# DLRM interaction tower on one core: preparation of the layers' weights dealt over steps 1 to 8, partly moved from VectorE to ScalarE

## Chip, cores, metric

One core of one Trainium2 chip. The metric is the device time of the whole program in microseconds (us), the median of the runs shown.

## What is computed

512 samples. 26 embedding rows of 64 numbers each are gathered per sample from 26 tables, projected, normalized, mixed to 32 vectors, and normalized again; with one vector from the dense features that makes 33 vectors of 128 numbers. The products of all pairs go through a linear layer with a layer norm, of which the first 384 outputs are kept, and a three-layer network follows.

```python
x = layer_norm(dense_t @ Wd.T, gd, bd)
y = layer_norm(jnp.einsum('bnd,ed->bne', sparse_t, Ws), gs, bs)
y = jnp.einsum('bne,pn->bep', y, Wsi)
y = layer_norm(y, gsi, bsi)
y = jnp.swapaxes(y, 1, 2)
T = jnp.concatenate([x[:, None, :], y], axis=1)
Z = jnp.einsum('bnd,bmd->bnm', T, T)
Zflat = Z[:, TRIL_I, TRIL_J]                  # 528 pairs
out = layer_norm(Zflat @ Wl.T, gl, bl)        # Wl: 512 x 528
z = out * mask                                # first 384
h = jnp.concatenate([z, r_dense_t], axis=1)
h = jnp.maximum(h @ W_top1 + b_top1, 0.0)
h = jnp.maximum(h @ W_top2 + b_top2, 0.0)
y = h @ W_top3
```

## The kernel before

The batch is 4 blocks of 128 samples, a block is 4 units of 32, so there are 16 steps, one unit each (`step(t)`, t from 0 to 15). Everything is float32. GpSimd issues 104 indirect DMAs (L253) that gather the table rows into `g_sb`, 26 per block, all ahead of any other work of its own. SyncE issues the loads: small weights first, then `wl` (L222) when the 4th slot has been gathered, `w1` (L224) and `w2` (L226) later; behind them the copies from `Zs` to `Zt` that lay the pair products of a block on partitions.

Each engine runs its own program, written out by hand in the order in which it is to execute, and the engines are coupled by semaphores only. Nothing is reordered by a scheduler. In step t:

- ScalarE copies U from psU (`keep_u`, L557) and the transposed rows of the next unit (`rows_out`, L544), squares B (L563), writes x into T (L578), takes the roots (`deviation_a` L551, `deviation_b` L569), and copies the four quarters of the last unit's pair products Zs from psZ (`keep_z`, L591). Extras stand at the end of the step.
- TensorE runs `mix` (L295, from scaled `g_sb` into psU), the transposes of the next unit (L269), `project` (L307, U into psB), `norms` (L280, psG), `inner` of the unit before (L322, psZ), and extras.
- VectorE adds the bias to B (`add_b`, L759), works on the norms of the next unit (L730, L737, L740, L745) and scales its rows (`scale_a`, L752), sums the squares (L766), and normalizes B into T (L771, L777). Extras stand at the start and at the end.

`mix(t)` needs `scale_a(t)`, which VectorE does in step t - 1; `keep_u(t)` needs `mix(t)`; `project(t)` needs `keep_u(t)`; `add_b(t)` needs `project(t)`. This is one loop over the three engines.

From step 6 on (`LINEAR = BU + 2`) the linear layer and the network of block b = 0, 1, 2 run among the steps (`late`), with j = 0 to 3 for the four steps of a block: `linear(b, ...)` (L338) from step 6, `layer1(b)` in step 8, `scale_h1(b)` and `add_hd(b)` in step 9. The last block runs behind the steps.

The weights of the linear layer and of the first layer need preparation before that, and this is what the change touches:

- `wl_g`: each of 5 pieces (`CW`) of 128 x 512 of `wl_sb`, minus its row mean, times `gg`. VectorE sums all of `wl_sb` (L957) and scales the sums (L959) in step 1, and does the 5 pieces (L963) in step 2.
- the shift: TensorE multiplies `am` with `wl_sb` into psW (`shift_part`, L461, 5 products, each two passes in float32) in step 1; VectorE takes their mean (L928 to L932) at the start of step 2; ScalarE writes the result over the first rows of `wl_g` (L657) in step 3, behind `rows_out`.
- `w1_g`: 3 pieces (`KZ`) of 128 x 512, times a column (L693), on ScalarE at the end of step 2.
- the bias: TensorE multiplies `w1_sb` with `bl_c` into psH (`bias_part`, L452, 12 products with one column, two passes each) in step 2; VectorE adds the layer's bias to it (L936) at the start of step 3, and ScalarE adds it to the 4 pieces of `hd` (L700), one at the end of each of steps 4 to 7.

Of the kernel before, what the change touches and what calls it, by code (L numbers as in the profile page):

```python
# [7 lines left out]
ALU = mybir.AluOpType  # L8
# [60 lines left out]
def tower(nc, table, ids, small, rows, bs_rows, dense, wl, w1, w2, out):  # L69
    with ExitStack() as ctx:  # L70
# [43 lines left out]
        wl_mean = sb("wl_mean", [P, CW])  # L114
# [147 lines left out]
        def _(pe):  # L262
# [99 lines left out]
            def layer1(b):  # L362
# [5 lines left out]
                if b == 0:  # L368
                    pe.wait_ge(w1_ready, 1)
# [86 lines left out]
            def shift_part():  # L456
                pe.wait_ge(am_ready, 1)
                pe.wait_ge(hd_ready, 3)
                pe.wait_ge(d_wl, 16)
                for jj in range(CW):  # L460
                    mm = pe.matmul(psW[0:NA, :], am[0:KL, jj, :], wl_sb[0:KL, jj, :], start=(jj == 0),  # L461
                                   stop=(jj == CW - 1))
                mm.then_inc(m_done, 1)
# [35 lines left out]
            def step(t):  # L499
# [16 lines left out]
                if t == 1:  # L516
                    x_sum()
                    shift_part()
                if t == 2:
                    bias_part()  # L520
# [17 lines left out]
        def _(act):  # L538
# [105 lines left out]
            def step(t):  # L644
# [9 lines left out]
                if t == 3:  # L654
                    act.wait_ge(m_shift, 1)
                    act.wait_ge(wl_scaled, 1)
                    act.activation(wl_g[0:NA, 0, :], psW[0:NA, :], ACT.Identity, bias=m_off[0:NA, :],  # L657
                                   scale=g_i[0:NA, :]).then_inc(m_kept, 1)
# [31 lines left out]
                if t == 2:  # L690
                    act.wait_ge(d_w1, 16)
                    for k in range(KZ):
                        last = act.activation(w1_g[:, k, :], w1_sb[:, k, :], ACT.Copy, scale=gl_c[:, k:k + 1])  # L693
                    last.then_inc(w1_ready, 1)
                if 4 <= t < 4 + K1:
                    f = t - 4
# [28 lines left out]
        def _(dve):  # L725
# [192 lines left out]
            def step(t):  # L918
# [7 lines left out]
                if t == 2:  # L926
# [7 lines left out]
                if t == 3:  # L934
# [20 lines left out]
                if t == 1:  # L955
                    dve.wait_ge(d_wl, 16)
                    dve.tensor_reduce(wl_sum[:, :], wl_sb[:, :, :], AX, ALU.add).then_inc(wl_summed, 1)  # L957
                    dve.wait_ge(wl_summed, 1)
                    dve.tensor_scalar(wl_mean[:, :], wl_sum[:, :], 1.0 / FLIN, None, ALU.mult).then_inc(wl_summed, 1)  # L959
                if t == 2:  # L960
                    dve.wait_ge(wl_summed, 2)
                    for jj in range(CW):
# [92 lines left out]
```

## Time and profile before

| | |
|---|---|
| median of 3 runs | 295.26 us (293.95 to 298.0) |
| profiled execution, its own time | 296.26 us |
| its span, first to last instruction | 294.4 us |
| mean granted TensorE clock | 0.762 |
| busy: TensorE matmuls | 151.6 us (51%) |
| busy: VectorE | 133.9 us (45%) |
| busy: ScalarE | 101.9 us (35%) |
| busy: GpSimd | 100.7 us (34%) |

The shares are means over a first half, in which the rows are gathered, and a second, in which the steps run one behind the other. A row of a timeline gives the start in us from the start of the span, the duration in us, engine and line, operation, output and input, the number of instructions merged into the row, and in brackets the idle time of the engine ahead of it with what ended it. Instructions of one engine overlap a little at their ends.

### The profile page before, as it was taken

Reading aid. Unit: us, or ns where it says so; the run is one execution under the profiler, and the core shown is the slowest. Engines: PE = TensorE matmul, PEld = TensorE weight load, DVE = VectorE, ACT = ScalarE, POOL = GpSimd, SP = SyncE. Lnnn points to the kernel's source line nnn. Section 1 sums busy time; section 2 is a strip of 40 time slices with the busy share of each in tenths; the row PEclk is TensorE's granted clock in tenths of the full one; section 3 lists DMA queues with packets and bytes.
Section 4 is the critical chain, followed back from the end, with each engine's and each line's share of the span. In section 5 each row is a group of like instructions: output and inputs, shape, how many; then the busy total and the mean of one; then the engine's idle time right before and its main releaser. Section 6 shows DMA issues by size and latency. Waiting matters only on the chain.

```text
span 294.4 us, 4637 instructions
## 1 busy us (share of the span) xinstructions
PE 151.6 (51%) x1819; PEld 114.5 (39%) x1819; DVE 133.9 (45%) x299; ACT 101.9 (35%) x230; POOL 100.7 (34%) x111
## 2 busy tenths in 40 slices
PE   0743304000215000300069995569898998898797
PEld 0623103000012000300032764437776777776696
DVE  4850203000000003200039778768989789978533
ACT  2020001000000100000024676767777767776522
POOL 2777777777777777773000000000000000000100
PEclk9995755555557555555558869979999999999999
DMA  7352331111111111110000000110002000100000
GB/s 197 99 205 60 101 98 23 27 27 27 27 26 26 24 26 27 27 27 18 0 2 0 3 0 2 24 22 2 3 3 46 0 2 2 40 9 24 22 2 0
DMA packets 6259, 9.59 MB, mean 33 GB/s; under 512 B 2687, under 2 KB 3794, under 8 KB 6110
## 3 DMA queue, kind: packets, MB, share of 16 engines
q0 software_dynamic: 3392, 3.45, 6.0%
q1 hardware_dynamic: 2488, 5.08, 5.6%
q10 hardware_dynamic: 358, 0.77, 1.1%
q8 instruction: 14, 0.23, 0.3%
q14 instruction: 7, 0.06, 0.1%
HBM read 8.01 MB, written 0.00 MB: 27 GB/s over the span
## 4 chain that ended last, share of the span: by engine, by line
issue 30%; PE 24%; another core or an unknown queue 18%; DVE 12%; ACT 12%; DMA 3%; SPq 1%; ACTq 0%; DVEq 0%
ACT Zs L591 6%; PE psB L307 5%; DVE B L759 3%; PE psW L338 3%; DVE qA L737 2%; DMA small_sb<-in_small 2%; PE psU L295 2%; DVE prod L730 2%; ACT U L557 2%; PE psW L461 2%; ACT sdB L569 1%; PE psG L280 1%; PE psZ L322 1%; DVE ssB L766 1%
## 5 line engine op out<-in xcount | busy, mean ns | idle before, releaser
L253 POOL DMA_INDIRECT g_sb<-in_table,row_id x104 | 99.2, 954 | 31.7 <-issue 31.4
L759 DVE TENSOR_TENSOR B<-psB,bias 128x512 f32<-128x512 f32 x32 | 20.7, 686 | 96.6 <-issue 49.7
L307 PE MATMUL psB<-U,ws_g 64*128 64x512 f32 x64 | 21.6, 756 | 62.7 <-ACT U L557 33.4
L295 PE MATMUL psU<-wsi_x,g_sb 128*128 128x192 f32 (+4 forms) x128 | 24.9, 345 | 47.8 <-issue 39.6
L210 POOL DMA_DIRECT2D Zt<-Zs x2 | 1.1, 550 | 140.3 <-ACT Zs L591 140.3
L295 PEld LDWEIGHTS psU<-wsi_x,g_sb 128*128 128x128 f32 x128 | 22.4, 218 | 51.8 <-issue 42.9
L591 ACT ACTIVATE Zs<-psZ 32x264 f32<-32x264 f32 x60 | 37.0, 617 | 1.3 <-PE psZ L322 0.2
L307 PEld LDWEIGHTS psB<-U,ws_g 64*128 64x128 f32 x64 | 5.6, 215 | 67.1 <-ACT U L557 37.4
L563 ACT ACTIVATE sqB<-B 128x512 f32<-128x512 f32 x32 | 19.7, 631 | 31.3 <-DVE B L759 31.3
L280 PEld LDWEIGHTS psG<-gram,sT 128*128 128x128 f32 x104 | 14.8, 217 | 31.6 <-issue 18.9
L280 PE MATMUL psG<-gram,sT 128*128 128x128 f32 x104 | 18.2, 320 | 17.1 <-issue 14.4
L557 ACT ACTIVATE U<-psU 128x512 f32<-128x512 f32 x16 | 9.5, 596 | 45.0 <-remote 40.1
L730 DVE TENSOR_TENSOR prod<-psG,g_sb 128x384 f32<-128x384 f32 (+1 forms) x16 | 9.3, 582 | 29.4 <-issue 15.4
L777 DVE TENSOR_TENSOR T<-B,rB 128x512 f32<-128x512 f32 x32 | 22.1, 692 | 1.1
L766 DVE TENSOR_REDUCE ssB<-sqB 128x16 f32<-128x512 f32 x32 | 21.6, 678 | 0.1
L338 PE MATMUL psW<-Zt,wl_g 127*128 127x128 f32 x120 | 14.8, 278 | 0.0
L544 ACT ACTIVATE sT<-psT 128x384 f32<-128x384 f32 (+1 forms) x16 | 8.3, 516 | 18.1 <-remote 12.1
L338 PEld LDWEIGHTS psW<-Zt,wl_g 127*128 127x128 f32 x120 | 13.9, 192 | 0.9 <-issue 0.8
L551 ACT ACTIVATE sdA<-qA,eps_c 128x6 f32<-128x6 f32 (+1 forms) x16 | 4.8, 300 | 24.4 <-issue 16.0
L322 PE MATMUL psZ<-T 128*32 128x33 f32 x960 | 11.8, 201 | 0.0
L322 PEld LDWEIGHTS psZ<-T 128*32 128x32 f32 x960 | 10.1, 112 | 1.9 <-issue 0.2
L269 PE MATMUL psT<-small_sb,g_sb 128*128 128x128 f32 x52 | 9.9, 311 | 0.0
(131 smaller groups left out, 218.3 us busy)
## 6 DMA issues: line engine op xcount, KB each, us to landing
g_sb<-in_table,row_id POOLq DMA_INDIRECT x104
wl_sb<-in_wl SPq DMA_DIRECT2D x1, 1280.0 KB
w_sb<-in_w SPq DMA_DIRECT2D x2, 512.0 KB
w_sb<-in_w SPq DMA_DIRECT2D x1, 768.0 KB
small_sb<-in_small SPq DMA_DIRECT2D x1, 615.5 KB, 6.2
dense_sb<-in_dense ACTq DMA_DIRECT2D x1, 512.0 KB, 3.5
Zt<-Zs SPq DMA_DIRECT2D x3, 80.0 KB
Zt<-Zs SPq DMA_DIRECT2D x3, 70.0 KB
```

Source lines behind the costliest of these rows:

```text
L253: pool.indirect_dma_start(g_sb[:, k, h * DSP:(h + 1) * DSP], None, table, bass.IndirectOffsetOnAxis(row_id[:, 2 * k + h:2 * k + h + 1], 0) ...
L280: mm = pe.matmul(psG[:, n * P:(n + 1) * P], sT[:, u % 2, n * P:(n + 1) * P], gram[:, :], start=True, stop=True)
L295: mm = pe.matmul(psU[:, (lo - US * j) * PROJ:(hi - US * j) * PROJ], g_sb[:, SLOTS * b + c, :], wsi_x[:, c, lo - s0:hi - s0, :], start=(n = ...
L307: pe.matmul(psB[h][:, :], ws_g[h * DSP:(h + 1) * DSP, :], U[h * DSP:(h + 1) * DSP, u % 2, :], start=True, stop=True).then_inc(B_done, 1)
L322: mm = pe.matmul(bank[gq * PROJ:(gq + 1) * PROJ, n * COLS:(n + 1) * COLS], T[:, u % 2, h, s, 2:2 + PROJ], T[:, u % 2, h, s, 0:COLS], start ...
L338: mm = pe.matmul(psW[:, f * BS:(f + 1) * BS], wl_g[0:KL, jj, f * P:(f + 1) * P], Zt[0:KL, b, :, jj, :], start=(jj == 0), stop=(jj == CW - 1))
L557: act.activation(U[:, u % 2, :], psU[:, :], ACT.Copy).then_inc(U_ready, 1)
L563: act.activation(sqB[:, h, :], B[:, h, :], ACT.Square).then_inc(B_squared, 1)
L591: act.activation(to, product, ACT.Copy).then_inc(Z_kept, 1)
L759: dve.tensor_tensor(B[:, h, :].rearrange("p (s j) -> p s j", j=PROJ), psB[h][:, :].rearrange("p (s j) -> p s j", j=PROJ), bias[:, :].rearr ...
L766: dve.tensor_reduce(ssB[:, h, :], sqB[:, h, :].rearrange("p (s j) -> p s j", j=PROJ), AX, ALU.add).then_inc(B_summed, 1)
L777: dve.tensor_tensor(T[:, u % 2, h, :, 2:], B[:, h, :].rearrange("p (s j) -> p s j", j=PROJ), rB[:, h, :].rearrange("p (s o) -> p s o", o=1 ...
```

## The change

Five edits, all in the order of the hand-written programs or in who does what:

- the sums of `wl` go from VectorE (one reduction of all 5 pieces, step 1) to ScalarE: five Identity activations with a summing output, two at the end of step 1, three at the end of step 2. Their main output goes to `wl_g` and is written over later.
- one VectorE instruction at the end of step 3 makes `wl_off` = -sum / 512 x `gg`; the five scalings of `wl` go from VectorE (step 2) to ScalarE, as `gg` x `wl` + `wl_off`, three at the end of step 4 and two at the end of step 5.
- `w1_g` goes from ScalarE (step 2) to VectorE, one piece at the end of each of steps 4, 5 and 6.
- the shift product is cut in two: two of its five products in step 1, three in step 2. VectorE's work on it goes to the start of step 3, and ScalarE's copy into `wl_g` from the middle of step 3 to the end of step 5.
- the bias product goes from step 2 to step 3, VectorE's addition from step 3 to step 4, and the four additions to `hd` from the ends of steps 4 to 7 to those of steps 5 to 8.

```diff
@@ -366,7 +366,7 @@
                 else:
                     pe.wait_ge(h1_scaled, b)
                 if b == 0:
-                    pe.wait_ge(w1_ready, 1)
+                    pe.wait_ge(w1_ready, KZ)
                 for f in range(K1):
                     mm = top1(b, f, psH[:, f * BS:(f + 1) * BS])
                 mm.then_inc(h1_done, 1)
@@ -453,14 +453,16 @@
                                        start=(k == 0), stop=(k == KZ - 1))
                 mm.then_inc(bz_done, 1)
 
-            def shift_part():
-                pe.wait_ge(am_ready, 1)
-                pe.wait_ge(hd_ready, 3)
-                pe.wait_ge(d_wl, 16)
-                for jj in range(CW):
+            def shift_part(lo, hi):
+                if lo == 0:
+                    pe.wait_ge(am_ready, 1)
+                    pe.wait_ge(hd_ready, 3)
+                    pe.wait_ge(d_wl, 16)
+                for jj in range(lo, hi):
                     mm = pe.matmul(psW[0:NA, :], am[0:KL, jj, :], wl_sb[0:KL, jj, :], start=(jj == 0),
                                    stop=(jj == CW - 1))
-                mm.then_inc(m_done, 1)
+                if hi == CW:
+                    mm.then_inc(m_done, 1)
 
             def x_part():
                 pe.wait_ge(x_col, 1)
@@ -515,8 +517,10 @@
                     dense_part(3)
                 if t == 1:
                     x_sum()
-                    shift_part()
+                    shift_part(0, 2)
                 if t == 2:
+                    shift_part(2, CW)
+                if t == 3:
                     bias_part()
                 if late and j == 0:
                     linear(b, 0, EARLY)
@@ -651,11 +655,6 @@
                 keep_u(t)
                 if t + 1 < UNITS:
                     rows_out(t + 1)
-                if t == 3:
-                    act.wait_ge(m_shift, 1)
-                    act.wait_ge(wl_scaled, 1)
-                    act.activation(wl_g[0:NA, 0, :], psW[0:NA, :], ACT.Identity, bias=m_off[0:NA, :],
-                                   scale=g_i[0:NA, :]).then_inc(m_kept, 1)
                 if late and j == 3:
                     relu1(b)
                 squares_b(t, 0)
@@ -687,13 +686,23 @@
                     act.activation(Zt[EXTRA:EXTRA + 2, :, :, 0, :],
                                    psH[EXTRA:EXTRA + 2, :].rearrange("p (b h s) -> p b h s", b=BLOCKS, h=2),
                                    ACT.Identity, bias=one_row[EXTRA:EXTRA + 2, :]).then_inc(x1_ready, 1)
-                if t == 2:
-                    act.wait_ge(d_w1, 16)
-                    for k in range(KZ):
-                        last = act.activation(w1_g[:, k, :], w1_sb[:, k, :], ACT.Copy, scale=gl_c[:, k:k + 1])
-                    last.then_inc(w1_ready, 1)
-                if 4 <= t < 4 + K1:
-                    f = t - 4
+                if t == 1:
+                    act.wait_ge(d_wl, 16)
+                for jj in {1: (0, 1), 2: (2, 3, 4)}.get(t, ()):
+                    act.activation(wl_g[:, jj, :], wl_sb[:, jj, :], ACT.Identity,
+                                   accum_out=wl_sum[:, jj:jj + 1]).then_inc(wl_summed, 1)
+                if t == 4:
+                    act.wait_ge(w_prep, 7)
+                for jj in {4: (0, 1, 2), 5: (3, 4)}.get(t, ()):
+                    act.activation(wl_g[:, jj, :], wl_sb[:, jj, :], ACT.Identity, bias=wl_off[:, jj:jj + 1],
+                                   scale=gg[:, jj:jj + 1]).then_inc(wl_scaled, 1)
+                if t == 5:
+                    act.wait_ge(m_shift, 1)
+                    act.wait_ge(wl_scaled, CW)
+                    act.activation(wl_g[0:NA, 0, :], psW[0:NA, :], ACT.Identity, bias=m_off[0:NA, :],
+                                   scale=g_i[0:NA, :]).then_inc(m_kept, 1)
+                if 5 <= t < 5 + K1:
+                    f = t - 5
                     if f == 0:
                         act.wait_ge(hd_ready, K1)
                         act.wait_ge(bz_ready, 1)
@@ -923,7 +932,7 @@
                 if late and j == 3:
                     scale_h1(b)
                     add_hd(b)
-                if t == 2:
+                if t == 3:
                     dve.wait_ge(m_done, 1)
                     dve.bn_stats(mstat[0:NA, :], psW[0:NA, :]).then_inc(m_prep, 1)
                     dve.wait_ge(m_prep, 1)
@@ -931,7 +940,7 @@
                     dve.wait_ge(m_prep, 2)
                     dve.tensor_scalar(m_off[0:NA, :], mmv[0:NA, 0:1], -1.0, g_i[0:NA, :], ALU.mult,
                                       ALU.mult).then_inc(m_shift, 1)
-                if t == 3:
+                if t == 4:
                     dve.wait_ge(bz_done, 1)
                     dve.tensor_tensor(b1_z[:, :], psH[:, 0:K1], b1_c, ALU.add).then_inc(bz_ready, 1)
                 if late and j == 0 and b:
@@ -952,17 +961,15 @@
                 norm_b(t, 1)
                 if late and j == 1:
                     keep_zT(b)
-                if t == 1:
-                    dve.wait_ge(d_wl, 16)
-                    dve.tensor_reduce(wl_sum[:, :], wl_sb[:, :, :], AX, ALU.add).then_inc(wl_summed, 1)
-                    dve.wait_ge(wl_summed, 1)
-                    dve.tensor_scalar(wl_mean[:, :], wl_sum[:, :], 1.0 / FLIN, None, ALU.mult).then_inc(wl_summed, 1)
-                if t == 2:
-                    dve.wait_ge(wl_summed, 2)
-                    for jj in range(CW):
-                        last = dve.tensor_scalar(wl_g[:, jj, :], wl_sb[:, jj, :], wl_mean[:, jj:jj + 1],
-                                                 gg[:, jj:jj + 1], ALU.subtract, ALU.mult)
-                    last.then_inc(wl_scaled, 1)
+                if t == 3:
+                    dve.wait_ge(wl_summed, CW)
+                    dve.scalar_tensor_tensor(out=wl_off[:, :], in0=wl_sum[:, :], scalar=-1.0 / FLIN, in1=gg[:, :],
+                                             op0=ALU.mult, op1=ALU.mult).then_inc(w_prep, 1)
+                if 4 <= t < 4 + KZ:
+                    k = t - 4
+                    if k == 0:
+                        dve.wait_ge(d_w1, 16)
+                    dve.tensor_scalar(w1_g[:, k, :], w1_sb[:, k, :], gl_c[:, k:k + 1], None, ALU.mult).then_inc(w1_ready, 1)
 
             for t in range(UNITS):
                 step(t)
```

TensorE, end of step 1 (psH: the column sums of x; psW with `am`: the shift product; psU: the mix of step 2), before with -, after with +:

```order
 L322 MATMUL psZ<-T 32x33 x32
-L474 MATMUL psH<-xT,ones 2x512
-L461 MATMUL psW<-wl_sb,am 34x512 x5
+L476 MATMUL psH<-xT,ones 2x512
+L462 MATMUL psW<-wl_sb,am 34x512 x2
 L295 MATMUL psU<-wsi_x,g_sb 128x96
 L295 MATMUL psU<-wsi_x,g_sb 128x192 x2
```

Three of the five shift products have left the place ahead of the mix of step 2.

TensorE, end of step 3 (psH with `w_sb`: the bias product; psU: the mix of step 4):

```order
 L280 MATMUL psG<-gram,sT 128x128 x4
 L322 MATMUL psZ<-T 32x33 x32
+L452 MATMUL psH<-small_sb,w_sb 128x1 x12
 L295 MATMUL psU<-wsi_x,g_sb 128x160
 L295 MATMUL psU<-wsi_x,g_sb 128x192 x2
```

The twelve bias products now stand ahead of the mix of step 4; in step 2, where they were, the other three shift products stand.

ScalarE, from the last root of step 5 to the start of step 6, before:

```order
L569 ACTIVATE sdB<-ssB,eps_c 128x16
L591 ACTIVATE Zs<-psZ 32x8x33
L700 ACTIVATE hd<-hd,b_z 128x512
L557 ACTIVATE U<-psU 128x512
L544 ACTIVATE sT<-psT 128x384
```

The same place after:

```order
L573 ACTIVATE sdB<-ssB,eps_c 128x16
L595 ACTIVATE Zs<-psZ 32x8x33
L697 ACTIVATE wl_g<-wl_sb,wl_off,gg 128x512 x2
L702 ACTIVATE wl_g<-psW,m_off,small_sb 34x512
L709 ACTIVATE hd<-hd,b_z 128x512
L561 ACTIVATE U<-psU 128x512
L548 ACTIVATE sT<-psT 128x384
```

Between the last Zs copy and the next copy of U there were one instruction and are now four; at the end of step 4 there was one and are three.

## Rows read from the trace of the kernel before

**Rows 1.** Page, busy tenths in 40 slices of 7.36 us, ScalarE and GpSimd.
```profile
ACT  2020001000000100000024676767777767776522
POOL 2777777777777777773000000000000000000100
```
**Rows 2.** Timeline of ScalarE, copies of U: start, us, what, idle before.
```profile
162.50 0.60 ACT L557 ACTIVATE U<-psU 128x512 f32<-128x512 f32 x1 [4.08 <-PE psU L295]
...
171.91 0.60 ACT L557 ACTIVATE U<-psU 128x512 f32<-128x512 f32 x1 [0.43 <-PE psU L295]
...
180.53 0.60 ACT L557 ACTIVATE U<-psU 128x512 f32<-128x512 f32 x1
...
188.33 0.60 ACT L557 ACTIVATE U<-psU 128x512 f32<-128x512 f32 x1
...
196.12 0.60 ACT L557 ACTIVATE U<-psU 128x512 f32<-128x512 f32 x1
...
204.67 0.60 ACT L557 ACTIVATE U<-psU 128x512 f32<-128x512 f32 x1
```

**Rows 3.** Timeline of ScalarE, steps 1 to 4, around the preparation.
```profile
157.74 0.68 ACT L687 ACTIVATE Zt<-psH,small_sb 2x512 f32<-2x512 f32 x1
...
169.59 1.90 ACT L693 ACTIVATE w_g<-w_sb,small_sb 128x512 f32<-128x512 f32 x3
...
173.26 0.76 ACT L657 ACTIVATE wl_g<-psW,m_off,small_sb 34x512 f32<-34x512 f32 x1
...
184.92 0.30 ACT L551 ACTIVATE sdA<-qA,eps_c 128x6 f32<-128x6 f32 x1 [0.47 <-DVE qA L740]
...
187.63 0.67 ACT L700 ACTIVATE hd<-hd,b_z 128x512 f32<-128x512 f32 x1
```

**Rows 4.** Timeline of VectorE, steps 1 to 4.
```profile
151.27 1.29 DVE L759 TENSOR_TENSOR B<-psB,bias 128x512 f32<-128x512 f32 x2 [31.45 <-remote]
...
158.37 2.81 DVE L957 TENSOR_REDUCE wl_sum<-wl_sb 128x5 f32<-128x2560 f32 x1
...
164.31 1.29 DVE L759 TENSOR_TENSOR B<-psB,bias 128x512 f32<-128x512 f32 x2 [1.88 <-PE psB L307]
...
170.43 2.37 DVE L963 TENSOR_SCALAR wl_g<-wl_sb,wl_mean,gg 128x512 f32<-128x512 f32 x5
...
174.67 1.29 DVE L759 TENSOR_TENSOR B<-psB,bias 128x512 f32<-128x512 f32 x2 [1.81 <-PE psB L307]
...
182.34 1.29 DVE L759 TENSOR_TENSOR B<-psB,bias 128x512 f32<-128x512 f32 x2 [1.05 <-PE psB L307]
```

**Rows 5.** Timeline of TensorE, steps 1 to 6.
```profile
156.08 5.09 PE L461 MATMUL psW<-wl_sb,am 127*34 127x512 f32 x10
...
165.08 0.77 PE L322 MATMUL psZ<-T 128*32 128x33 f32 x64
165.77 3.65 PE L452 MATMUL psH<-small_sb,w_sb 128*128 128x1 f32 x24
169.29 2.59 PE L295 MATMUL psU<-wsi_x,g_sb 128*128 128x64 f32 x8
...
186.21 1.33 PE L295 MATMUL psU<-wsi_x,g_sb 128*128 128x128 f32 x8 [2.35 <-DVE g_sb L752]
...
188.98 1.13 PE L307 MATMUL psB<-U,ws_g 64*128 64x512 f32 x4 [1.10 <-ACT U L557]
...
196.77 1.87 PE L307 MATMUL psB<-U,ws_g 64*128 64x512 f32 x4 [0.42 <-ACT U L557]
```

**Rows 6.** Windows: busy us of each engine, then PEclk, DMA share, GB/s.
```profile
156.00:158.00 2.00, 2.00 (x4) 0.48 (x4) 1.93 (x6) 1.93 (x5) 0.00 (x0) 0.66 0.00 0
166.00:168.00 2.00, 2.00 (x18) 2.00 (x18) 1.90 (x6) 1.51 (x6) 0.00 (x0) 0.90 0.00 0
168.00:170.00 2.00, 2.00 (x10) 2.00 (x11) 1.93 (x6) 1.95 (x5) 0.00 (x0) 0.50 0.01 4
...
194.00:196.00 2.00, 1.99 (x11) 1.93 (x11) 1.93 (x5) 1.95 (x5) 0.00 (x0) 0.72 0.07 15
```

More of the change, by code:

```diff
@@ L113, in tower @@
         wl_sum = sb("wl_sum", [P, CW])
-        wl_mean = sb("wl_mean", [P, CW])
+        wl_off = sb("wl_off", [P, CW])
         mstat = sb("mstat", [P, 6])
```

## Prediction

> **What bounds the kernel now.** I read the slices first, then the copy of U that opens every step, then what each engine waits for around it. The slices [rows 1] show two halves. Up to about 147 us GpSimd issues gathers and ScalarE is nearly idle; from there on ScalarE is busy six to seven tenths of the time and GpSimd not at all. VectorE's first addition after that comes at 151.27 us, after 31.45 us without work [rows 4]. Everything ahead of it, on all engines, is the same code in both kernels, because the first edited instruction stands at the end of step 1. So I leave these 151 us alone and look at what follows.
>
> From there the starts of the copy of U are a clock of the steps [rows 2]: 162.50, 171.91, 180.53, 188.33, 196.12, 204.67 us, so steps 2 to 6 take 9.41, 8.62, 7.80, 7.79 and 8.55 us. Steps 4 and 5 are plain ones, with one scaling of hd behind them. In step 4 the addition to B starts 1.81 us after U's copy (182.34 against 180.53) [rows 2, 4]. The hd scaling starts at 187.63, behind the last Zs copy, and the next copy of U at 188.33 [rows 2, 3], and neither row shows idle time before it. TensorE's mix, which that copy reads, had run from 186.21 for 1.33 us, to 187.54 [rows 5]. So ScalarE is the last to arrive at the end of a plain step: 7.10 us after U's copy it can take a first extra instruction, and each extra there moves the whole loop by its own spacing, 0.70 us for this form less the gap that the copy would have anyway.
>
> The longer steps 1 and 2 have another bound. U(2) waited 4.08 us for the mix in psU [rows 2], which stood behind the ten passes of the shift product (156.08, 5.09 us) [rows 5]. In step 2 the 24 passes of the bias product ran 165.77 to 169.42 and the mix behind them 169.29 to 171.88 [rows 5], just where U(3) starts (171.91). In step 3 the projection ran at half clock.
>
> VectorE is not that bound. Its sum over wl (2.81 us) is in step 1 and its five scalings (2.37 us) are in step 2, and still the additions behind them, at 164.31 and 174.67, waited 1.88 and 1.81 us for psB [rows 4]. Taking this work from VectorE is worth nothing by itself.
>
> **The change part by part, on the profiled execution (296.26 us, span 294.4).**
>
> Step 1. Six of the ten shift passes go. The granted clock was 0.66 in 156 to 158 us [rows 6]: it went from 1.2 to 2.4 GHz about 1.3 us in, so the passes took 0.85 and then 0.43 us. Four end at 156.08 + 1.3 + 2.5 x 0.43 = 158.5, and the mix of 1.33 us ends at 159.8. ScalarE adds two sums behind the Zt copy, which starts at 157.74 and lasts 0.68 us [rows 3]; the nearest row, three copies with a scale operand in 1.90 us [rows 3], gives 0.63 each, so they end at about 159.6. U(2) starts at 159.85 instead of 162.50: 2.65 us gained.
>
> Step 2. The bias product goes and six shift passes come, 2.6 us at full clock. With the Z products ending 3.35 us after U (165.85 against 162.50) [rows 2, 5] they end at +5.95 and the mix at +7.3. ScalarE now does three sums where it had three scalings of w1, at the same place, +7.09 (169.59 against 162.50), and ends at 7.09 + 1.90 = +8.98. That is the step: 0.43 us gained.
>
> The price of a sum is not shown, as no ScalarE instruction in this trace has a summing output. The bounds are 0.63 us as for a copy, and 0.63 + 0.3 us, as if each carried a small instruction of its own as long as the 0.30 us root beside it [rows 3]. Below 0.63 nothing speaks for it: 512 elements must still pass. I take 0.63, the nearest row; the other end costs 0.3 in step 1 and 0.9 in step 2, 1.2 us in all.
>
> Step 3. The bias product now stands here. Its 3.65 us [rows 5] were 1.8 us at 2.4 GHz and the rest at 1.2 (the clock was 0.90 in 166 to 168 and 0.50 in 168 to 170 [rows 6]); all fast would be 2.7 us, all slow 5.4. It starts 3.7 us after U (3.35 and about 0.3 for a fourth gathered slot). What TensorE did before the clock fell was the Z products and these one-column products; what comes here is the same work in the same order, so I take the same fall: 3.7 + 3.65 + 2.45 for a mix at 1.2 GHz (it began when the bias product's 3.65 us were over, at 169.42, and ended at 171.88 [rows 5]) = 9.8 us, against 8.62. That is 1.2 us lost. All fast it would be 3.7 + 2.7 + 1.33 = 7.75, 0.9 gained. The three short VectorE instructions on psW go from the start of step 2 to that of step 3 and their reader comes later; in both places they lie in the wait for psB, of which 1.88 us were left behind them [rows 4].
>
> Step 4. Two more ScalarE instructions at the end: three scalings of wl in place of one of hd, 2 x 0.70 = 1.4 us. Low clock carried over from step 3 makes the projection 1.87 instead of 1.13 us [rows 5], 0.75 more. Sum 9.95 against 7.80: 2.15 lost.
>
> Step 5. Two scalings of wl, the shift copy from psW and hd, where there was hd alone. The shift copy was 0.76 us at 173.26 and stood ahead of the squares, where ScalarE then waited anyway; now it stands where ScalarE is last. Three extras at 0.70, plus 0.2 because it waits for a semaphore that ScalarE itself raises in the instruction before (estimate, a guess between nothing and one small instruction of 0.30) = 2.3 lost, step 10.1.
>
> Steps 4 to 6 on VectorE: one scaling of w1 each, 2.37 / 5 = 0.47 us, inside the wait of 1 to 2 us for psB: nothing. Step 6 and 7: one hd scaling before and after, nothing. Step 8: the fourth hd scaling, which was in step 7; 0.5 lost there, because step 8 had none, and the ones of steps 4 to 7 become 5 to 8, which is already counted. No DMA is moved, and SyncE's and GpSimd's queues are the same.
>
> Sum: -2.65 - 0.43 + 1.2 + 2.15 + 2.3 + 0.5 = +3.1 us. The profiled execution would be 299.3. It lay 1.0 above the median of 295.26, so the forecast for the median is 298.3 us.
>
> **A rule of the Trainium skill that speaks against this change.** On this trace VectorE scales 128x512 in 0.47 us and ScalarE in 0.63 us [rows 3, 4]. The Trainium skill, page "ScalarE: Activation LUTs", section "Rules for kernel authors", says to give plain adds and multiplies to VectorE rather than to ScalarE. The trace agrees, 0.47 against 0.63. The same page, section "What ACT_TABLE_LOAD costs", prices each per-partition operand of an ACTIVATE at about 93 ns; by it a scaling with bias and scale would be some 0.09 us dearer than hd's with one operand, and five of them 0.45 us on top of my sum.
>
> **The rivals.**
>
> A, no fall of the clock in step 3. For it: the fall depends on what lies in front, and the other one (0.72 in 194 to 196 [rows 6]) came while the mix ran behind idle time, so placement matters. Against it: the same products are now followed by a longer idle time of TensorE. Step 3 takes 7.75, step 4 has no slow projection: 3.1 - 2.05 - 0.75 = +0.3 us, 295.6.
>
> B, VectorE was the hidden bound. Then the removed 2.81 + 2.37 us of it count fully beside the shorter product and the ScalarE extras are hidden by later waits: 2.65 + 0.43 + 5.18 = 8.3 us gained at most, 287.0. Against it: VectorE waits 1.8 us for psB behind each of the two [rows 4].
>
> C, slower than before by more than a measurement can leave open: the clock stays at 1.2 GHz from step 3 through step 6, because the extras leave TensorE idle for 1.4 to 2.3 us more in steps 4 and 5. Against it: the fall in 166 to 168 was over by the time of step 4's projection, as the 1.13 us of a projection at full clock are there again in steps 4 and 5 [rows 5]. The price: the rest of the bias product (5.4 - 3.65 = 1.75), slow Z and G products ahead of it (about 1, an estimate: as much as the mix's 2.45 less 1.33), and in steps 4 and 5 0.75 for the projection and about 0.7 for the norms' products (estimate, the same ratio on a shorter run), of which 0.75 is counted already. 3.1 + 2.75 + 2.9 - 0.75 = +8.0, 303.3. It passes +5.9 us once two of the three steps stay low.
>
> D, summing outputs are dear: +1.2 on the forecast, 299.5.
>
> **How the numbers follow.** Forecast with the fall 0.45 (D inside it as its upper part), A 0.40, C 0.09, B 0.03, the rest (between A and B) 0.03. About 2% (5.9 us) is what a measurement of this kernel can tell from no change. Faster by over 2%: B, 0.03. Slower by over 2%: C less its milder half, and the top of D with a second fall, 0.08 (301.2 is the bound). Within 2%: 0.89. The range leaves out B, most of C and little else: A's 295.6 less 2 us for the spread of the runs (293.95 to 298.0) gives 293.5; D's 299.5 with one more slow projection (0.75) and 1.5 us of that spread gives 301.8.
>
> **What would show it.** Right: U(2) about 2.6 us earlier after the restart of VectorE; steps 4 and 5 at 9 to 10 us with ScalarE working without a gap from the last Zs copy to U's copy; the five sums at about 0.63 us; additions still waiting for psB in steps 4 to 6. Wrong: steps 4 and 5 below 8.5 us, or ScalarE idle ahead of U's copy there; sums above 0.9 us; a bias product of 2.7 us and full clock from 157 us on (A); VectorE's addition following its own work without a wait (B); granted clock 0.5 over three steps (C); or a restart of VectorE that is not near 151 us, which would mean that the first half is not fixed as I assumed.

## The result

The changed kernel takes 297.54 us (median of 31 runs, 295.9 to 302.42) against 294.85 us (31 runs, 292.13 to 298.0): ratio 1.0098, 95% interval 1.0078 to 1.0119. It is slower by 2.7 us by the medians and by 2.9 us by the ratio. The forecast was 298.3 us: a change of +3.1 us, worked out on the profiled execution (296.26 us) and put on the median of 295.26 us.

The copies of U of the changed kernel, in the timeline of ScalarE, answer to [rows 2]:

```profile
157.47 0.60 ACT L561 ACTIVATE U<-psU 128x512 f32<-128x512 f32 x1 [0.64 <-PE psU L295]
...
175.60 0.60 ACT L561 ACTIVATE U<-psU 128x512 f32<-128x512 f32 x1 [0.79 <-PE psU L295]
...
185.85 0.60 ACT L561 ACTIVATE U<-psU 128x512 f32<-128x512 f32 x1
...
195.79 0.58 ACT L561 ACTIVATE U<-psU 128x512 f32<-128x512 f32 x1
...
205.90 0.60 ACT L561 ACTIVATE U<-psU 128x512 f32<-128x512 f32 x1 [1.01 <-PE psU L295]
```

Step 2 starts at 157.47 us instead of 162.50. U(t) stands for the copy of U of step t. The lengths of the steps stand in the table, each the distance of two such starts (rows not shown here included), for the two kernels and for the experiments told below. From U(9) to the end of the span it is 73.6 us in the kernel before, 73.6 in the changed one, and 73.7 in the fastest version (e8), so the whole difference lies ahead of step 9.

| us | U(2) at | step 2 | 3 | 4 | 5 | 6 | 7 | 8 | steps 2 to 8 |
|---|---|---|---|---|---|---|---|---|---|
| before | 162.50 | 9.41 | 8.62 | 7.80 | 7.79 | 8.55 | 8.82 | 7.31 | 58.30 |
| changed | 157.47 | 9.06 | 9.07 | 10.25 | 9.94 | 10.11 | 8.82 | 7.81 | 65.06 |
| e1, TensorE's part | 158.63 | 9.03 | 9.02 | 7.94 | 7.79 | 9.61 | 8.83 | 7.32 | 59.54 |
| e7, shift whole | 161.45 | 9.05 | 7.71 | 10.24 | 9.95 | 10.04 | 8.83 | 7.80 | 63.62 |
| e2, four at the ends | 159.94 | 9.35 | 8.68 | 9.03 | 9.19 | 7.81 | 8.83 | 7.33 | 60.22 |
| e3, four in the gaps | 161.32 | 9.04 | 9.84 | 8.48 | 7.79 | 7.82 | 8.81 | 7.33 | 59.11 |
| e9, more on VectorE | 160.72 | 9.03 | 9.07 | 9.02 | 8.23 | 7.81 | 8.80 | 7.32 | 59.28 |
| e4, ScalarE's work in the gaps | 158.17 | 9.07 | 11.91 | 7.32 | 7.31 | 9.96 | 8.33 | 7.31 | 61.21 |
| e5, filler | 160.22 | 9.05 | 10.52 | 9.30 | 9.95 | 7.79 | 8.81 | 7.79 | 63.21 |
| e6, all in the gaps | 158.84 | 8.88 | 7.82 | 9.12 | 9.07 | 7.78 | 8.33 | 7.31 | 58.31 |
| e8, all in the gaps, and filler | 158.25 | 7.41 | 7.66 | 7.31 | 7.33 | 7.40 | 8.33 | 7.33 | 52.77 |

Each line is one execution, and the clock of TensorE falls in other places in each; a single step's length is to be read with that in mind. The profiled executions of e4, e5 and e6 lay 3.4, 2.9 and 2.4 us above the medians of their kernels and that of e2 1.9 us below, so their lines stand on the slow and on the fast side.

The ends of steps 2, 4 and 5 on ScalarE (timeline) answer to [rows 3]:

```profile
164.57 0.62 ACT L692 ACTIVATE wl_g<-wl_sb 128x512 f32<-128x512 f32 x1
165.10 0.18 ACT L692 ACTIVATION_READ_ACCUMULATOR wl_g<-wl_sb 128x1 f32 x1
165.19 0.61 ACT L692 ACTIVATE wl_g<-wl_sb 128x512 f32<-128x512 f32 x1
...
183.65 2.17 ACT L697 ACTIVATE wl_g<-wl_sb,wl_off,gg 128x512 f32<-128x512 f32 x3
...
192.93 1.48 ACT L697 ACTIVATE wl_g<-wl_sb,wl_off,gg 128x512 f32<-128x512 f32 x2
194.50 0.78 ACT L702 ACTIVATE wl_g<-psW,m_off,small_sb 34x512 f32<-34x512 f32 x1
195.18 0.71 ACT L709 ACTIVATE hd<-hd,b_z 128x512 f32<-128x512 f32 x1
```

The sums come in pairs: an ACTIVATE and an ACTIVATION_READ_ACCUMULATOR of 0.18 us that starts 0.09 us before the ACTIVATE ends. The next sum starts 0.62 us after the first, about as a copy would (0.63). The three scalings of step 4 take 2.17 us, and U's copy follows at 185.85, 2.20 us after their start; in step 5 the four extras fill 192.93 to 195.79. No idle time stands ahead of the copies of U that end steps 4 and 5: ScalarE is last.

VectorE's additions (timeline) answer to [rows 4]:

```profile
83.12 0.69 DVE L768 TENSOR_TENSOR B<-psB,bias 128x512 f32<-128x512 f32 x1 [41.20 <-issue]
...
152.81 0.25 DVE L780 RECIPROCAL rB<-sdB 128x16 f32<-128x16 f32 x1 [44.07 <-ACT sdB L573]
...
178.36 1.29 DVE L768 TENSOR_TENSOR B<-psB,bias 128x512 f32<-128x512 f32 x2 [2.64 <-PE psB L307]
...
184.47 0.48 DVE L972 TENSOR_SCALAR w_g<-w_sb,small_sb 128x512 f32<-128x512 f32 x1
...
198.53 1.29 DVE L768 TENSOR_TENSOR B<-psB,bias 128x512 f32<-128x512 f32 x2 [4.29 <-PE psB L307]
```

The first addition of step 1 stood at 83.12 us here and not at 151.27, and after 44.07 us without work VectorE went on at 152.81 us with the normalization at the end of step 1. So the two executions entered the second half at different points of step 1. In steps 4 to 6 VectorE waits for psB ahead of its additions, longer than before: up to 4.29 us in step 6. Its w1 scalings (0.48 us, as at 184.47) disappear in these waits.

TensorE (timeline) answers to [rows 5]:

```profile
153.71 2.43 PE L462 MATMUL psW<-wl_sb,am 127*34 127x512 f32 x4
156.07 1.36 PE L295 MATMUL psU<-wsi_x,g_sb 128*128 128x96 f32 x8
...
168.24 1.90 PE L280 MATMUL psG<-gram,sT 128*128 128x128 f32 x8
...
171.10 3.19 PE L452 MATMUL psH<-small_sb,w_sb 128*128 128x1 f32 x24
174.16 1.41 PE L295 MATMUL psU<-wsi_x,g_sb 128*128 128x160 f32 x8
...
176.25 2.08 PE L307 MATMUL psB<-U,ws_g 64*128 64x512 f32 x4
...
196.42 2.08 PE L307 MATMUL psB<-U,ws_g 64*128 64x512 f32 x4 [2.50 <-ACT U L561]
...
206.55 1.13 PE L307 MATMUL psB<-U,ws_g 64*128 64x512 f32 x4 [0.25 <-ACT U L561]
```

The four shift passes end at 156.14 and the mix follows at 156.07. In step 3 the norms' products ran slow (1.90 us), the bias product took 3.19 us and the mix 1.41, at full clock again. The projections of step 4 (176.25) and step 6 (196.42) took 2.08 us, against 1.13 and 1.87 in the kernel before. The copy U(7) waited 1.01 us for the mix in psU: at the end of step 6 TensorE was last, not ScalarE. The windows that answer to [rows 6], coarser:

```profile
160.00:170.00 10.00, 8.11 (x96) 4.76 (x94) 7.57 (x17) 7.97 (x20) 0.00 (x0) 0.92 0.01 2
...
190.00:200.00 10.00, 5.97 (x21) 3.85 (x21) 5.40 (x12) 7.08 (x15) 0.00 (x0) 0.62 0.02 3
```

In 190 to 200 us the granted clock was 0.62 of 2.4 GHz: mostly 1.2 GHz. The clock fell while the mix at 191.53 us ran, behind 2.35 us of idle time, and stayed low to about 202 us: over the end of step 5, where ScalarE worked off its four extras and TensorE had nothing to do, and over the projection and the norms' products of step 6.

### The profile page after: what moved, and what is told of

Its sections match the earlier page's. It is cut to its first block, busy times and chain, and to the rows that moved or that the text cites. A ratio compares the mean times of both kernels' runs of the same rounds, so it can differ in the third digit from the quotient of the medians.

```text
span 296.1 us, 4646 instructions
## 1 busy us (share of the span) xinstructions
PE 154.5 (52%) x1819; PEld 116.5 (39%) x1819; DVE 130.5 (44%) x296; ACT 106.9 (36%) x242; POOL 101.2 (34%) x111
## 4 chain that ended last, share of the span: by engine, by line
issue 44%; PE 28%; ACT 12%; DVE 7%; POOL 5%; DMA 3%; SPq 0%; ACTq 0%; DVEq 0%
PE psB L307 7%; ACT Zs L595 6%; POOL g_sb L253 5%; PE psZ L322 4%; PE psW L338 4%; PE psU L295 3%; PE psG L280 3%; DVE B L768 2%; ACT U L561 2%; DVE qA L746 2%; DVE prod L739 2%; DMA ids_sb<-in_ids 1%; ACT sdB L573 1%; PE psH L452 1%; PE psB L358 1%
## 5 line engine op out<-in xcount | busy, mean ns | idle before, releaser
L322 PE MATMUL psZ<-T 128*32 128x33 f32 x960 | 18.7, 207 | 65.2 <-issue 65.2
L322 PEld LDWEIGHTS psZ<-T 128*32 128x32 f32 x960 | 14.3, 117 | 69.9 <-issue 68.5
L307 PE MATMUL psB<-U,ws_g 64*128 64x512 f32 x64 | 20.9, 734 | 37.7 <-issue 27.1
L295 PE MATMUL psU<-wsi_x,g_sb 128*128 128x192 f32 (+4 forms) x128 | 23.8, 335 | 16.0 <-issue 10.7
L295 PEld LDWEIGHTS psU<-wsi_x,g_sb 128*128 128x128 f32 x128 | 21.3, 210 | 20.0 <-issue 13.2
L780 DVE RECIPROCAL rB<-sdB 128x16 f32<-128x16 f32 x32 | 7.8, 244 | 44.4 <-ACT sdB L573 44.4
L338 PE MATMUL psW<-Zt,wl_g 127*128 127x128 f32 x120 | 15.5, 287 | 0.0
L338 PEld LDWEIGHTS psW<-Zt,wl_g 127*128 127x128 f32 x120 | 14.6, 200 | 0.9 <-issue 0.8
```

The source lines that it names most:

```text
L295: mm = pe.matmul(psU[:, (lo - US * j) * PROJ:(hi - US * j) * PROJ], g_sb[:, SLOTS * b + c, :], wsi_x[:, c, lo - s0:hi - s0, :], start=(n = ...
L307: pe.matmul(psB[h][:, :], ws_g[h * DSP:(h + 1) * DSP, :], U[h * DSP:(h + 1) * DSP, u % 2, :], start=True, stop=True).then_inc(B_done, 1)
L322: mm = pe.matmul(bank[gq * PROJ:(gq + 1) * PROJ, n * COLS:(n + 1) * COLS], T[:, u % 2, h, s, 2:2 + PROJ], T[:, u % 2, h, s, 0:COLS], start ...
L338: mm = pe.matmul(psW[:, f * BS:(f + 1) * BS], wl_g[0:KL, jj, f * P:(f + 1) * P], Zt[0:KL, b, :, jj, :], start=(jj == 0), stop=(jj == CW - 1))
```

## Experiments

All ratios are against the kernel before, on the same chip.

**e1: TensorE's part alone.** From the kernel before:

```diff
...
-                    shift_part()
+                    shift_part(0, 2)
                 if t == 2:
+                    shift_part(2, CW)
+                if t == 3:
                     bias_part()
...
-                if t == 2:
+                if t == 3:
                     dve.wait_ge(m_done, 1)
...
-                if t == 3:
+                if t == 4:
                     dve.wait_ge(bz_done, 1)
```

> Before, with only TensorE's part of the change: the shift product in two parts and the bias product in step 3 (VectorE's short work on each one step later); sums, scalings and hd stay where they were. My theory (ScalarE is last at the end of a plain step, TensorE in step 1): step 1 gains 2.65 us, step 2 is then set by ScalarE's three w1 scalings at 8.98 us (gains 0.4), step 3 takes 9.1 us as in the changed kernel (loses 0.5): 2.6 us faster, ratio 0.991. Rival (the loss of the whole change lies in TensorE's part, the bias product and the clock in step 3): not faster, ratio 1.000 or above.

Measured: 293.56 us, ratio 0.9964 (0.9934 to 0.9994). It is faster, so the loss of the whole change is not in TensorE's part, but by 1.1 us and not 2.6; the expected 0.991 lies outside the interval. Steps 2 to 5 of the profiled execution are as expected. Step 6 is not (timeline of TensorE):

```profile
185.26 1.13 PE L307 MATMUL psB<-U,ws_g 64*128 64x512 f32 x4 [1.09 <-ACT U L561]
186.32 0.94 PE L280 MATMUL psG<-gram,sT 128*128 128x128 f32 x6
...
193.06 2.08 PE L307 MATMUL psB<-U,ws_g 64*128 64x512 f32 x4 [0.54 <-ACT U L561]
195.07 1.65 PE L280 MATMUL psG<-gram,sT 128*128 128x128 f32 x6
```

Projection and norms of step 6 took 2.08 and 1.65 us, where those of step 5 (185.26) took 1.13 and 0.94: the clock was at 1.2 GHz for all of both. In the kernel before, the projection of step 6 was slow as well, 1.87 us [rows 5], but the step was 1.1 us shorter. My number had kept step 6 as it was. Whether this is what is missing of the gain, one execution does not show: its span of 291.8 us is 2.6 us below that of the kernel before, whose profiled execution lay above the median.

**e7: the changed kernel with the shift product whole in step 1.**

```diff
-                    shift_part(0, 2)
-                if t == 2:
-                    shift_part(2, CW)
+                    shift_part(0, CW)
```

> The changed kernel with the whole shift product back in step 1. My theory: step 1 loses 2.6 us again and step 2 gains nothing, as ScalarE sets it: 2.6 us on top of the changed kernel's ratio of 1.010, ratio 1.019. Rival (TensorE's work is only moved: what step 1 gained step 2 had lost): no change against the changed kernel, ratio 1.010.

Measured: 299.43 us, ratio 1.0154 (1.0116 to 1.0191). The two parts are worth 1.7 us, with some 1.2 either way; moved work alone (1.010) is excluded. In the table step 2 is as long as in the changed kernel, 9.05 against 9.06, and U(2) is 4 us later. Over all profiled executions here the five with the shift whole in step 1 (before, e2, e3, e9, e7) have U(2) at 161.2 us on average, the six with two parts (changed, e1, e4, e5, e6, e8) at 158.6: 2.6 us apart, as worked out, though single ones scatter by up to 1.6. U(1) stood anywhere between 68 and 150 us; of two executions whose U(1) came at about the same time, the one with two parts has U(2) 1 to 4 us earlier.

**e2 and e3: four more ScalarE instructions, at the ends of steps 4 and 5 or in the gaps ahead of the squares.** From the kernel before; the results go to a scratch tile that nothing reads:

```diff
+                if t in (4, 5):
+                    for n in range(2):
+                        act.activation(xscr[:, n, :], w1_sb[:, n, :], ACT.Copy, scale=gl_c[:, n:n + 1])
```

In e2 these lines stand ahead of the hd scaling, in e3 ahead of `squares_b(t, 0)`.

> Before, plus two ScalarE copies of 128x512 with a scale at the end of steps 4 and 5 (results not used). My theory: each moves the loop by its spacing of 0.63 to 0.70 us, 2.6 to 2.8 us in all, ratio 1.009. Rival (ScalarE is busy 35% of the time, so a little more of it hides): no change, ratio 1.000.

> The same four copies in steps 4 and 5, but ahead of the squares, where ScalarE waits 1.56 us for B. My theory: 2 x 0.63 fits into the wait, ratio 1.000 to 1.001. Rival (more work on ScalarE costs wherever it stands): 2.6 us, ratio 1.009, as at the end.

Measured: e2 297.49 us, ratio 1.0086 (1.0050 to 1.0121); e3 294.59 us, ratio 0.9995 (0.9969 to 1.0022). The same four instructions cost 2.5 us in one place and nothing that can be measured in the other. ScalarE of e2, steps 4 and 5 (timeline):

```profile
185.08 1.29 ACT L698 ACTIVATE xscr<-w_sb,small_sb 128x512 f32<-128x512 f32 x2
...
187.00 0.60 ACT L558 ACTIVATE U<-psU 128x512 f32<-128x512 f32 x1
...
189.54 1.23 ACT L564 ACTIVATE sqB<-B 128x512 f32<-128x512 f32 x2 [1.56 <-DVE B L763]
```

and of e3, step 5:

```profile
189.54 1.33 ACT L664 ACTIVATE xscr<-w_sb,small_sb 128x512 f32<-128x512 f32 x2
191.21 1.23 ACT L564 ACTIVATE sqB<-B 128x512 f32<-128x512 f32 x2 [0.34 <-DVE B L763]
```

In e2 U's copy (187.00) stands directly behind the extras and the hd scaling, and 1.56 us of idle time follow ahead of the squares (189.54). In e3 the same two copies stand in that idle time and leave 0.34 us of it.

**e9: more work on VectorE.** From the kernel before, three scalings ahead of `if t == 2` at the end of the step:

```diff
+                if t in (1, 2):
+                    for n in range(3):
+                        dve.tensor_scalar(xscr[:, n, :], wl_sb[:, n, :], 2.0, None, ALU.mult)
```

> Before, plus three VectorE scalings of 128x512 at the end of step 1 and three at the end of step 2 (results not used), 1.42 us each time behind the sums and the scalings of wl. My theory (VectorE waits 1.88 and 1.81 us for psB behind them): ratio 1.000 to 1.001. Rival B (VectorE is the hidden bound there): 2.8 us, ratio 1.010.

Measured: 295.45 us, ratio 1.0011 (0.9978 to 1.0044). VectorE's timeline:

```profile
158.89 1.09 DVE L963 TENSOR_SCALAR xscr<-wl_sb 128x512 f32<-128x512 f32 x3
...
162.53 1.29 DVE L760 TENSOR_TENSOR B<-psB,bias 128x512 f32<-128x512 f32 x2 [1.51 <-PE psB L308]
...
168.64 1.09 DVE L963 TENSOR_SCALAR xscr<-wl_sb 128x512 f32<-128x512 f32 x3
169.65 2.37 DVE L967 TENSOR_SCALAR wl_g<-wl_sb,wl_mean,gg 128x512 f32<-128x512 f32 x5
...
172.00 1.28 DVE L760 TENSOR_TENSOR B<-psB,bias 128x512 f32<-128x512 f32 x2
```

The three took 1.09 us and not 1.42. Behind those of step 1 VectorE still waited 1.51 us for psB; behind those of step 2 there was nothing left to wait for (172.00 has no idle time), so the room was used up there and hardly more. (The kernel before had 1.81 us left there, but its projection was at half clock; here it was not.) Rival B is out: its 2.8 us, ratio 1.010, lies outside the interval.

**e4: ScalarE's work of the changed kernel in the gaps.** The lines at the end of the step are taken out and these put ahead of `squares_b(t, 0)`:

```diff
...
+                for jj in {4: (0, 1), 5: (2, 3), 6: (4,)}.get(t, ()):
+                    act.activation(wl_g[:, jj, :], wl_sb[:, jj, :], ACT.Identity, bias=wl_off[:, jj:jj + 1],
+                                   scale=gg[:, jj:jj + 1]).then_inc(wl_scaled, 1)
+                if t == 6:
...
+                    act.activation(wl_g[0:NA, 0, :], psW[0:NA, :], ACT.Identity, bias=m_off[0:NA, :],
+                                   scale=g_i[0:NA, :]).then_inc(m_kept, 1)
+                for f in {7: (0, 1), 8: (2, 3)}.get(t, ()):
...
+                    act.activation(hd[:, f, :], hd[:, f, :], ACT.Identity, bias=b1_z[:, f:f + 1]).then_inc(hd_biased, 1)
```

> The changed kernel with ScalarE's scalings of wl, the copy of the shift and the four hd scalings taken from the ends of the steps and put ahead of the squares, at most two per step: wl in steps 4, 5, 6, the shift copy in step 6, hd in steps 7 and 8. My theory: steps 4 to 8 lose all their end instructions (three, four, one, one, one of 0.7 us): 6 to 7 us faster than the changed kernel, ratio about 0.987. Rival (the clock and not ScalarE's place sets steps 4 to 6): at most 1 us from the shorter idle time, ratio 1.006 or more.

Measured: 291.43 us, ratio 0.9883 (0.9838 to 0.9927), some 6 us below the changed kernel and 3.5 below the one before. Steps 4 and 5 take 7.3 us. Its step 3 took 11.91 us, and the timeline of TensorE says why:

```profile
168.95 1.58 PE L280 MATMUL psG<-gram,sT 128*128 128x128 f32 x8
...
171.49 5.28 PE L452 MATMUL psH<-small_sb,w_sb 128*128 128x1 f32 x24
176.64 2.48 PE L295 MATMUL psU<-wsi_x,g_sb 128*128 128x160 f32 x8
```

The clock had fallen on the norms' products (1.58 us instead of 1.16), ahead of the bias product. All of the bias product ran at 1.2 GHz, 5.28 us, and the mix behind it took 2.48. That is the "all slow" end of the prediction's step 3 (5.4 us). Step 6 took 9.96 us here, its projection 2.08 us, although no extra stood at the end of step 5.

**e6: the last three sums in the gaps too, and the bias product in two halves.** From e4 (`bias_part` gets bounds as `shift_part` has, and the sums of `(2, 3)` and `(4,)` stand ahead of the squares):

```diff
-                for jj in {1: (0, 1), 2: (2, 3, 4)}.get(t, ()):
+                    for jj in (0, 1):
...
+                for jj in {2: (2, 3), 3: (4,)}.get(t, ()):
...
-                if t == 3:
-                    bias_part()
+                if t == 3:
+                    bias_part(0, 2)
+                if t == 4:
+                    bias_part(2, K1)
...
-                if t == 4:
+                if t == 5:
                     dve.wait_ge(bz_done, 1)
```

> As e4, and the last three sums ahead of the squares of steps 2 and 3, and the bias product half in step 3 and half in step 4. My theory: step 2 falls from 9.1 to about 7.5 us and step 3 from 9.1 to about 8: 2.5 us faster than e4, ratio about 0.978. Rival: with no work at the ends TensorE's clock falls or the first part of the run takes the gain, ratio equal to that of e4.

Measured: 290.27 us, ratio 0.9826 (0.9790 to 0.9863). My 0.978 lies just below the interval, and the interval overlaps that of e4, so a gain over e4 is not shown. In the profiled execution step 3 took 7.82 us, near the 8 I expected, but step 2 took 8.88 and not 7.5, and steps 4 and 5 took 9.1 us with no instruction at their ends. TensorE's timeline there, and ScalarE's copy U(5):

```profile
176.19 2.07 PE L307 MATMUL psB<-U,ws_g 64*128 64x512 f32 x4
...
182.18 2.45 PE L295 MATMUL psU<-wsi_x,g_sb 128*128 128x128 f32 x8 [0.93 <-DVE g_sb L767]
...
184.66 0.60 ACT L565 ACTIVATE U<-psU 128x512 f32<-128x512 f32 x1 [0.90 <-PE psU L295]
...
185.31 2.08 PE L307 MATMUL psB<-U,ws_g 64*128 64x512 f32 x4
```

Projections of 2.07 and 2.08 us and a mix of 2.45, for which U(5) waited 0.90 us: with ScalarE's work out of the way, TensorE at the slow clock is what is left in this execution.

**e5: filler products in the changed kernel.**

```diff
+            def filler(n):
+                pe.wait_ge(bz_ready, 1)
+                for k in range(n):
+                    pe.matmul(psH[:, :], ones_sb[:, :], dense_sb[:, k % 2, :], start=True, stop=True)
...
+                if t in (5, 6):
+                    filler(t - 4)
                 project(t)
...
+                if t in (4, 5):
+                    filler(2)
```

> The changed kernel with products on TensorE whose result nothing reads, in its idle time: 2 of 128x512 behind the pair products of steps 4 and 5, 1 ahead of the projection of step 5 and 2 ahead of that of step 6. Theory that the low clock costs a part: step 6 ran at 1.2 GHz and took 10.1 us instead of 8.5, step 4 lost 0.75: 2 to 3 us faster than the changed kernel, ratio about 1.001. Rival (the clock is not on the path, as ScalarE is last anyway): no gain, or a loss where a filler stands ahead of a projection, ratio 1.010 or above.

Measured: 295.93 us, ratio 1.0045 (1.0011 to 1.0079), 1.6 us below the changed kernel and less than the 2 to 3 us that I expected, though the rival's 1.010 is excluded. Step 6 took 7.79 us instead of 10.11. That is what the products were meant to do, but one execution does not prove it: e2, e3 and e9 have 7.8 us there without them. A fall in step 3, ahead of the first filler, was there too (10.52 us).

**e8: e6 with filler.** The same products into psT, which is free at that point:

```diff
                 if t == 3:
                     bias_part(0, 2)
+                    filler(1)
                 if t == 4:
                     bias_part(2, K1)
+                    filler(1)
+                if t == 5:
+                    filler(2)
```

> As e6, and products of 128x512 whose result nothing reads behind the bias product of steps 3 and 4 (one each) and behind the pair products of step 5 (two). If the low clock in steps 4 and 5 of e6 (9.1 us each instead of 7.3) hangs on TensorE's idle time there, the clock stays up and it is 2 to 4 us faster than e6, ratio about 0.973. Rival (the fall comes from the one-column products or from chance, and the filler changes nothing or costs its own time): the ratio of e6, 0.983, or above.

Measured: 286.53 us, ratio 0.9719 (0.9690 to 0.9749): 8.3 us faster than the kernel before, and all six runs lie within 286.45 to 288.06. Against e6 it is 3.2 us by the ratios, and the intervals do not touch. The only difference from e6 is the filler, so here the filler is shown to be the cause. Its windows:

```profile
160.00:170.00 10.00, 9.75 (x174) 6.32 (x172) 9.50 (x20) 7.75 (x19) 0.00 (x0) 1.00 0.02 4
170.00:180.00 10.00, 9.34 (x114) 6.57 (x115) 8.75 (x22) 8.89 (x21) 0.00 (x0) 1.00 0.00 0
180.00:190.00 10.00, 8.35 (x102) 4.89 (x102) 8.41 (x20) 9.15 (x19) 0.00 (x0) 1.00 0.16 34
190.00:200.00 10.00, 9.75 (x139) 8.47 (x141) 8.95 (x20) 8.40 (x18) 0.00 (x0) 1.00 0.01 2
```

Granted clock 1.00 from 160 us on, where the changed kernel had 0.92 at first and 0.62 in 190 to 200 us. TensorE's timeline of steps 4 and 5:

```profile
177.95 1.10 PE L471 MATMUL psT<-dense_sb,ones_sb 128*128 128x512 f32 x2
179.01 1.33 PE L295 MATMUL psU<-wsi_x,g_sb 128*128 128x128 f32 x8
...
181.28 1.13 PE L307 MATMUL psB<-U,ws_g 64*128 64x512 f32 x4 [0.61 <-ACT U L573]
...
183.90 1.98 PE L471 MATMUL psT<-dense_sb,ones_sb 128*128 128x512 f32 x4
186.32 1.36 PE L295 MATMUL psU<-wsi_x,g_sb 128*128 128x96 f32 x8 [0.43 <-DVE g_sb L775]
```

The filler (177.95, 183.90) ends as the mix can start or 0.43 us ahead of it, and projection and mix run at full clock. This version beats both kernels.

## Why the forecast came out right, and where its terms did not

**The bound.** Shown. ScalarE is last at the end of a plain step: e2 against e3. VectorE is not the bound: e9. TensorE set step 1: e7 and the two groups of U(2). The medians agree on ScalarE's share. The whole change is 1.34% of the time slower than TensorE's part alone (1.0098 against 0.9964), 4.0 us with some 1.1 either way, and what ScalarE's extras cost in the profile is 1.50 us in step 4, 2.15 in step 5 and 0.50 in step 8, 4.15 us in all.

**Step 1, -2.65 us.** The averages of the profiled executions give -2.6, e7 -1.7 with a wide interval. The changed kernel's own profile shows -5.0 for U(2), of which 2.4, if the averages are right, belong to the first part of the execution and not to the change: with one and the same code ahead of it, U(2) stood anywhere from 159.94 to 162.50. The prediction had taken the first 151 us as fixed because the code is the same. They are not: VectorE's first addition of step 1 stood at 83.12 us in the changed kernel and at 151.27 in the kernel before, and U(0) and U(1) tens of us apart.

**Step 2, -0.43 us, and the price of a sum.** 9.06 against 9.41. The sums cost what a copy costs, 0.62 us from one to the next; rival D is out.

**Step 3, +1.2 us.** The profile shows +0.45. The fall of the clock came, but earlier: on the norms' products (1.90 us), and it was over before the mix (1.41 us instead of 2.45). The five executions with the whole bias product in this step took 7.7 to 11.9 us, 9.65 on average, and the four with it in step 2 (before, e2, e3, e9) 9.05. This term was drawn from a single execution, and it is a spread rather than a size.

**Step 4, +2.15 us.** The profile shows +2.45: 2.20 us for the three scalings, so 0.73 each rather than 0.70, and a projection of 2.08 us. The low clock was not carried over from step 3, as the prediction had it: it was up again for the mix and fell a second time. The Trainium skill, page "ScalarE: Activation LUTs", section "What ACT_TABLE_LOAD costs", prices an additional per-partition operand at about 93 ns. Here the five scalings of wl, with two such operands, lasted 0.79 us on average and the four of hd, with one, 0.68, so the trace agrees.

**Step 5, +2.3 us.** The profile shows +2.15.

**Step 6, 0.** This is the term that failed: +1.56 us. The projection and the norms ran at 1.2 GHz throughout, and e7 has the same (10.04 us). In both, TensorE had been idle for over 2 us ahead of step 6's projection, because ScalarE stood between them with four extras, and rival C had named such idle time as a cause. That it is the cause is not shown. e1 (9.61 us) and e4 (9.96 us) have the same slow projection, 2.08 us, behind only 0.54 and 0.29 us of idle time, and e2, with three instructions at the end of step 5, has a step 6 of 7.81. In e5 products in the idle time went with 7.79 us. Nor was the 8.55 us of the kernel before a fixed size: it holds a projection of 1.87 us, and without the fall the step takes 7.8 (e2, e3, e9). What decides where the clock falls stays open.

**Step 8, +0.5 us.** The profile shows +0.50.

**The sum.** The terms of steps 2 to 8 as measured in the one profile are +6.8 us, with -2.6 for step 1 +4.2, against 2.9 measured over 31 runs. A single execution is 1 to 2 us off in either direction: step 3 alone differs by 1.4 us between the changed kernel and e7, whose code is the same there, and the clock accounts for it (norms' products 1.90 against 1.16 us, pair products 1.11 against 0.76, bias product 3.19 against 2.81). Against this profile the forecast took step 3 0.75 us too high and step 6 1.56 too low, which cancels only by half. That its +3.1 us came so close to the 2.9 is therefore in part luck: ScalarE's terms were right, those of the clock were not.

Rival A (no fall at all) is not what happened, though e7 comes near it in step 3: its bias product took 2.81 us and the step 7.71, against A's 7.75, and yet its projection of step 4 took 2.08 us. Rival C in its full form did not happen either, though a low clock in step 6 did.

## What to carry to other kernels

A preparation that is dealt over the steps of a pipelined loop costs nothing only in the place where its engine waits. Find in each step where the engine is last and where it is first: here the same two instructions cost 1.25 us per step at the end, ahead of the copy that the loop waits for, and nothing that can be measured 1 us further on, ahead of the squares. An engine that is busy a third of the time can still be the one that sets the loop.

If the matmul engine idles for one or two us in each step, look at its granted clock before and after the change. Here four products that nothing reads were worth 3.2 us (e8 against e6). One profiled execution tells where the clock fell in that execution and not where it falls in the next: a term for the clock needs several, or a range.

## What the runs showed of the hardware that was not expected

- The clock of TensorE did not come back while the one-column products of the bias ran back to back, engine busy all the time: in e4 it had fallen on the norms' products, and the 24 passes took 5.28 us at 1.2 GHz. In e1 and e7 the clock was up when they began and stayed up through all 24 (2.81 us). With 128x512 products behind each half it stayed at 2.4 GHz from 160 us on (e8).
- A ScalarE sum consists of two instructions in the trace, but when another follows, the reading of the accumulator (0.18 us) costs nothing that shows: the next sum starts 0.09 us after it does.
- During most of the time in which GpSimd issues gathers, TensorE crawls. The changed kernel's timeline of TensorE:

```profile
120.90 0.22 PE L322 MATMUL psZ<-T 128*32 128x33 f32 x1 [2.58 <-issue]
123.70 0.22 PE L322 MATMUL psZ<-T 128*32 128x33 f32 x1 [2.58 <-issue]
...
140.50 0.22 PE L322 MATMUL psZ<-T 128*32 128x33 f32 x1 [2.58 <-issue]
```

  GpSimd's last gather started here at 135.77 us. Pair products that take 0.77 us for all 64 at other times came one every 2.8 us in the record (1.4 us if every second one is missing from it), with nothing to wait for that the profile shows. It speeds up only after the last gather, and the steps run freely from about 152 us on. The gathers alone do not explain it: U(0) of the changed kernel came at 24.97 us, in the midst of them. U(0) stood between 24 and 87 us and U(1) between 68 and 150 in the executions told of here, and U(2) between 157.5 and 162.5 in all of them. What holds TensorE back there was not tried and stays open. It takes more than a third of the run, and is the place to look next.
